# Three reorderings in an eight-layer kernel: bias rows, Mamba's gates, and the way of queries and keys through memory

## The chip, the cores and the metric

One core of a Trainium2 chip runs the whole kernel in one launch. The metric is the device time of one execution, in microseconds (us). Engines: TensorE (PE, with its weight loads PEld), VectorE (DVE), ScalarE (ACT), GpSimd (POOL), and SyncE (SP), which here only issues DMAs.

## The reference

Input x is 4 sequences of 256 positions with 256 features, float32. Eight residual layers follow, each on a layer-normalized x (this is the reference cut to what the change touches):

```
x = x + rwkv(layernorm(x))
x = x + top1_moe(layernorm(x))      # 8 experts of 256x256, softmax gate, expert bias b
x = x + mamba2(layernorm(x))
x = x + top1_moe(layernorm(x))      # the same weights
x = x + attention_a(layernorm(x))   # 16 heads of 16, 4 key groups
x = x + top4_moe(layernorm(x))      # 32 experts, silu(gate) * up, down
x = x + attention_b(layernorm(x))   # the same form, with an ALiBi bias
x = x + top4_moe(layernorm(x))

# top1_moe:  out = (onehot * gate) @ (x @ W[e].T + b[e])
# mamba2:    gate, hBC, dt = split(x @ in_proj.T);  hBC = silu(conv4(hBC));  dt = softplus(dt + bias)
#            y = chunked state-space scan(hBC, dt);  out = (norm * rms(y * silu(gate))) @ out_proj.T
```

## The kernel before, in words

Each engine has its own instruction list, written out by hand layer by layer; between the lists stand semaphores, and every engine works strictly in order. Tokens are 8 tiles of 128 (`TILES`), two tiles (a `pair`) to a sequence. `X` holds the residual stream. `claim` (L301) lets TensorE wait until the bank of PSUM that it takes is free.

**Sorted expert layers** (`moe0`, L529, layers MOE0 and MOE0B). Tokens are sorted by expert into 15 blocks of 128 rows (`NB0`). POOL gathers the rows of a block from DRAM into one of 8 buffers (L1835). TensorE turns block j+1 (L563), ScalarE copies it to SBUF (L1025), TensorE multiplies block j with its expert's weights (L596), VectorE copies the product out (L1438), SP stores it (L2031). When all are stored POOL gathers each tile's rows back (L1841) and VectorE adds them, times the gate, to `X` (L1460, `add_pair`). The bias is separate: `cmb`, the one-hot table times the gate, is turned by eight small transposes (L577), copied by ScalarE (L1016) and multiplied with the 8x256 biases, one product of two passes per tile (L584); VectorE adds it to `X` (L1429) and `add_pair` waits for that. Before, four tiles' biases stand ahead of the blocks, the other four each behind one of blocks 0 to 3, on TensorE and VectorE alike.

**Mamba** (`mamba`, L604, L1031, L1463). Per sequence b: `conv(b)` on TensorE makes the six channel chunks (L618) into banks 2 to 4 or 5 to 7, ScalarE scales by the last tap and adds the bias (L1041), VectorE adds three more taps in 18 instructions (`taps(b)`, L1477), ScalarE applies SiLU (`convolved`, L1047). `gates(b)` makes the gate's products in banks 0 and 1 (L627), ScalarE's SiLU takes them out (L1054). `dt_proj` (L723) is 32 small products. TensorE's order before is conv(0), gates(0), conv(1), gates(1), conv(2), gates(2), dt, conv(3), gates(3); between conv(b) and gates(b) stand the transposes of the next pair (L467). VectorE starts the softplus chain of dt (L1488 to L1506) behind taps(1), waits in it twice for ScalarE (L1065 to L1069, behind the last gates), and then makes taps(3). Only then can the loop over heads start in full (`head_work`, `mixing`, L1542).

**Attention** (`attention`, L728, L1123, L1574, L1893; DMAs in `stack`, L1997). Queries and keys of one sequence come out of TensorE with (head, feature) in the partitions and go to SBUF in float32 (L1136, L1147). `split` (L428, L423 to L426) takes each apart into three bf16 parts: keys, then query half 0, then half 1, then values. VectorE does it for sequence 0 of a layer, POOL for the others. SP stores the parts to DRAM (`k_parts`, `q_parts`, L2004, L2007) and loads them back six times each (L2015, L2018) with the 16 features in partitions and all heads side by side, so that one bf16 product sums all pairs of parts. The stored order is (part, head, feature, position): a load gathers runs of 256 positions, 512 bytes. TensorE's first score of a sequence (L788) waits for all twelve loads. For seq >= 2 SP waits for the heads two sequences back ahead of the key loads. The next sequence's stores wait for all loads of this one.

The lines of the code that set the order of SP's queue and of the first score:

```
sp.wait_ge(as_["kparts"], seq + 1)                              # L2003, then the key store
for c in range(DC): sp.wait_ge(as_["qparts"], DC*seq + c + 1)   # L2005, each with its query store
sp.wait_ge(k_out, 16 * (seq + 1))                               # L2009, then six key loads
sp.wait_ge(q_out, 16 * DC * (seq + 1))                          # L2016, then six query loads
if i == 0: pe.wait_ge(qk_in, 16 * 2 * len(SLOTS_Q) * (seq + 1)) # L782, TensorE
```

Of the kernel before, what the change touches and what calls it, by code (L numbers as in the profile page):

```python
# [31 lines left out]
E0 = 8  # L32
# [26 lines left out]
def build(nc, a, out):  # L59
    with ExitStack() as ctx:  # L60
# [214 lines left out]
        q_d = nc.dram_tensor("q_parts", [PARTS, HEADS, HD, T], BF16, kind="Internal").ap()  # L275
        k_d = nc.dram_tensor("k_parts", [PARTS, NG, HD, T], BF16, kind="Internal").ap()
# [8 lines left out]
        qk_in = sem("qk_in")  # L285
# [142 lines left out]
        def split(queue, eng, steps, r, b):  # L428
# [3 lines left out]
            if seq >= 1:  # L432
# [4 lines left out]
                       q_rest[rows_, cols_]).then_inc(as_["kparts"], 1)  # L437
            for c in range(DC):
# [19 lines left out]
        def _(pe):  # L458
# [70 lines left out]
            def moe0(layer):  # L529
# [38 lines left out]
                for j in range(NB0):  # L568
# [3 lines left out]
                    cols0.append(nc.tensor.snap(e * D, min_val=0, max_val=(E0 - 1) * D))  # L572
                pe.wait_ge(m0["cmb"], r + 1)
# [12 lines left out]
                for t in range(TILES // 2):  # L586
                    bias(t)
                turn_rows(0)
                for j in range(NB0):
                    n = r * NB0 + j  # L590
                    if j + 1 < NB0:
                        turn_rows(j + 1)
                    pe.wait_ge(m0["xbT"], n + 1)
                    p = claim(pe, 2 + j % 2, ("y0", n), (m0["yb"], n + 1))
                    for c in range(DC):
                        ins = mm(p[:, 0:D], xbT0[:, j % 2, c, :], f0_w[:, c, bass.ds(cols0[j], D)], start=(c == 0), stop=(c == DC - 1))  # L596
                    ins.then_inc(full[2 + j % 2], 1)
                    if j < TILES // 2:
                        bias(TILES // 2 + j)
# [4 lines left out]
            def mamba():  # L604
# [123 lines left out]
            def attention(layer, start=None):  # L728
# [48 lines left out]
                def scores(j):  # L777
# [180 lines left out]
        def _(act):  # L958
# [33 lines left out]
            def moe0(layer):  # L992
# [20 lines left out]
                for k in range(2):  # L1013
# [17 lines left out]
            def mamba():  # L1031
# [26 lines left out]
                for b in range(B):  # L1058
# [11 lines left out]
                    if b >= 1:  # L1070
                        convolved(b - 1)
# [1068 lines left out]
```

## Time and profile before

| | us |
|---|---|
| median of 3 runs | 974.67 (971.94 to 976.14) |
| the profiled execution, its own time | 976.12 |
| its span, first to last instruction | 974.3 |
| TensorE busy / VectorE busy | 696.8 / 569.0 |
| ScalarE busy / POOL busy | 374.6 / 391.3 |
| share of the chain that ended last: PE, DVE, issue, DMA, ACT, POOL | 49, 24, 9, 6, 5, 5% |
| mean clock granted to TensorE | 0.807 |

Times in the trace count from the span's start. A row of the timeline is start, duration, engine, line, operation, written tile <- read tiles, shapes and the count of merged instructions; in brackets is how long the engine was idle before it and what ended that. A clock of 1.00 is 2.4 GHz, 0.50 is 1.2 GHz. The layers follow each other: sorted experts 1 with its blocks from 98 to 134, Mamba's convolutions from 145, its head loop from 208, sorted experts 2 from 311 to 348, attention A from 358, expert layer from 500, attention B from 648, expert layer from 790.

### The profile page before, as it was taken

Reading aid. Unit: us, or ns where it says so; the run is one execution under the profiler, and the core shown is the slowest. Engines: PE = TensorE matmul, PEld = TensorE weight load, DVE = VectorE, ACT = ScalarE, POOL = GpSimd, SP = SyncE. Lnnn points to the kernel's source line nnn. Section 1 sums busy time; section 2 is a strip of 40 time slices with the busy share of each in tenths; the row PEclk is TensorE's granted clock in tenths of the full one; section 3 lists DMA queues with packets and bytes.
Section 4 is the critical chain, followed back from the end, with each engine's and each line's share of the span. In section 5 each row is a group of like instructions: output and inputs, shape, how many; then the busy total and the mean of one; then the engine's idle time right before and its main releaser. Section 6 shows DMA issues by size and latency. Waiting matters only on the chain.

```text
span 974.3 us, 18641 instructions
## 1 busy us (share of the span) xinstructions
PE 696.8 (72%) x5528; PEld 555.7 (57%) x5528; DVE 569.0 (58%) x1678; ACT 374.6 (38%) x1124; POOL 391.3 (40%) x532
## 2 busy tenths in 40 slices
PE   3574959858775955898864999735898864999800
PEld 2453545536554634787752888623788752888700
DVE  6996247376674244776857444354878857444432
ACT  2212114552221113775721555303667730555400
POOL 4411531054532443330006666375721006666374
PEclk9796579979985577997965999957989965999955
DMA  8000330000000326678100555437333000555443
GB/s 320 16 22 22 93 103 12 0 1 1 11 23 27 103 86 108 179 186 159 34 23 28 175 181 182 136 102 137 79 43 57 24 23 23 162 183 183 146 118 97
DMA packets 69451, 87.87 MB, mean 90 GB/s; under 512 B 10064, under 2 KB 59992, under 8 KB 68260
## 3 DMA queue, kind: packets, MB, share of 16 engines
q1 hardware_dynamic: 57136, 46.06, 18.0%
q0 software_dynamic: 11424, 31.21, 11.2%
q10 hardware_dynamic: 800, 9.44, 3.3%
q8 instruction: 51, 0.84, 0.4%
q14 instruction: 40, 0.33, 0.1%
HBM read 56.78 MB, written 29.88 MB: 89 GB/s over the span
## 4 chain that ended last, share of the span: by engine, by line
PE 49%; DVE 24%; issue 9%; DMA 6%; ACT 5%; POOL 5%; SPq 1%; DVEq 0%; POOLq 0%; ACTq 0%
PE bank L925 9%; PE bank L938 6%; PE bank L596 4%; PE bank L908 3%; POOL early L1941 3%; PE bank L618 2%; DMA early<-grouped_y,slot 2%; PE bank L799 2%; PE bank L817 2%; PE bank L666 2%; PE bank L771 2%; ACT late L1171 2%; PE bank L584 2%; DVE st L1267 2%; DVE early L1701 2%
## 5 line engine op out<-in xcount | busy, mean ns | idle before, releaser
L1928 POOL DMA_INDIRECT late<-normed_x,tok x128 | 121.2, 947 | 64.5 <-PE bank L908 58.4
L1800 POOL TENSOR_TENSOR rstd<-ve,neghalf 128x2 f32<-128x2 f32 (+1 forms) x28 | 21.4, 763 | 228.0 <-DVE ve L1272 227.6
L925 PE MATMUL bank<-arena,late 128*128 x512 | 109.9, 338 | 0.0
L1731 DVE TENSOR_TENSOR late<-late,bank 128x96 f32<-128x96 f32 x128 | 32.5, 254 | 109.5 <-ACT late L1231 109.5
L1598 DVE TENSOR_TENSOR late<-bank,late 128x384 f16<-128x384 f32 x128 | 71.0, 555 | 30.3 <-ACT late L1171 30.1
L1225 ACT ACTIVATE late<-bank 128x256 f32<-128x256 f32 x128 | 49.1, 383 | 94.7 <-PE bank L908 94.7
L925 PEld LDWEIGHTS bank<-arena,late 128*128 128x128 f32 x512 | 82.5, 195 | 4.1 <-issue 1.2
L799 PE MATMUL bank<-mats,late 128*128 128x128 f32 x384 | 73.6, 306 | 15.2 <-ACT late L1163 11.4
L467 PE MATMUL bank<-mats,xn 128*128 128x128 f32 x128 | 29.8, 352 | 72.4 <-DVE xn L1277 56.4
L817 PEld LDWEIGHTS bank<-vt,late 128*128 128x128 f16 x1920 | 68.7, 98 | 18.9 <-issue 15.7
L817 PE MATMUL bank<-vt,late 128*128 128x17 bf16 x1920 | 68.7, 172 | 14.8 <-DVE late L1613 14.3
L1941 POOL DMA_INDIRECT early<-grouped_y,slot x64 | 60.9, 952 | 42.9 <-DMA grouped_y<-late 24.3
L938 PE MATMUL bank<-arena,late 96*128 x256 | 76.7, 382 | 0.0
L1171 ACT ACTIVATE late<-bank 128x384 f16<-128x384 f32 x128 | 63.7, 497 | 28.9 <-PE bank L799 28.5
L965 ACT ACTIVATE xT<-bank 128x256 f32<-128x256 f32 x64 | 23.9, 387 | 105.8 <-PE bank L467 105.2
L467 PEld LDWEIGHTS bank<-mats,xn 128*128 128x128 f32 x128 | 17.7, 177 | 79.5 <-DVE xn L1277 42.9
L1163 ACT ACTIVATE late<-bank,nmax 128x256 f32<-128x256 f32 x128 | 61.1, 477 | 0.0
L1764 DVE SCALAR_TENSOR_TENSOR X<-early,wts,X 128x256 f32<-128x256 f32 x64 | 32.1, 502 | 47.6 <-DMA early<-grouped_y,slot 46.0
L1162 ACT ACTIVATE late<-bank,nmax 128x128 f32<-128x128 f32 x128 | 47.4, 371 | 31.3 <-DVE nmax L1593 28.9
L799 PEld LDWEIGHTS bank<-mats,late 128*128 128x128 f32 x384 | 45.4, 157 | 23.6 <-ACT late L1163 17.0
L908 PE MATMUL bank<-mats,late 128*128 128x128 f32 x256 | 51.0, 281 | 9.6 <-DMA late<-normed_x,tok 9.6
L1736 DVE COPY late<-bank 128x256 f32<-128x256 f32 x128 | 54.3, 424 | 2.3 <-PE bank L938 1.1
(289 smaller groups left out, 1703.9 us busy)
## 6 DMA issues: line engine op xcount, KB each, us to landing
grouped_y<-late SPq DMA_DIRECT2D x143, 128.0 KB, 1.9
early<-q_parts SPq DMA_DIRECT2D x48, 128.0 KB, 4.9
arena<-in_gu_w ACTq DMA_DIRECT2D x4, 1536.0 KB, 7.3
normed_x<-xn SPq DMA_DIRECT2D x32, 128.0 KB, 1.8
q_parts<-late SPq DMA_DIRECT2D x16, 192.0 KB, 2.4
arena<-in_dn_w ACTq DMA_DIRECT2D x2, 1536.0 KB, 11.2
late<-normed_x,tok POOLq DMA_INDIRECT x143, 2.8
early<-in_f_w SPq DMA_DIRECT2D x1, 2048.0 KB
```

Of the source, the lines that this page charges most:

```text
L799: ins = nc.tensor.transpose(p[:, c * P:(c + 1) * P], pexp[:, n % 3, c * P:(c + 1) * P], ident)
L817: ins = mm(bank[bk][:, lo:lo + VW], w[:, n % 3, c * P:(c + 1) * P], vt[:, seq % 3, l, h * NG + g, :], start=(k == 0), stop=(k == len(todo) ...
L908: ins = nc.tensor.transpose(bank[k][:, i * P:(i + 1) * P], xb[:, c % 4, i * P:(i + 1) * P], ident)
L925: ins = mm(bank[2 + k][:, 0:2 * FI], xbT[:, k, i, :], gu_w[:, i, bass.ds(e, 2 * FI)], start=(i == 0), stop=(i == DC - 1))
L938: mm(bank[6 + k][:, 0:D], hT[:, k, :], dn_w[:, bass.ds(e, D)], start=True, stop=True).then_inc(s["down"], 1)
L1163: nc.scalar.activation(pexp[:, n % 3, P:3 * P], p[:, P:3 * P], ACT.Exp, bias=nmax[:, n % 4, 1:2]).then_inc(as_["exp"], 1)
L1171: nc.scalar.activation(p_hi[:, n % 3, :], filled_bank(("turn", n))[:, 0:3 * P], ACT.Copy).then_inc(as_["hi"], 1)
L1225: nc.scalar.activation(xbT[:, k, :, :], bank[k][:, 0:D].rearrange("p (c n) -> p c n", c=DC), ACT.Copy).then_inc(s["xbT"], 1)
L1598: V.tensor_tensor(p_lo[:, n % 3, :], filled_bank(("turn", n))[:, 0:3 * P], p_hi[:, n % 3, :], ALU.subtract).then_inc(as_["lo"], 1)
L1736: V.tensor_copy(yb[:, c % NXB, :], bank[6 + k][:, 0:D]).then_inc(s["yb"], 1)
L1928: G.indirect_dma_start(out=xb[:, j % NXB, :], out_offset=None, in_=xn_d[:], in_offset=bass.IndirectOffsetOnAxis(ap=tok[:, j:j + 1], axis=0 ...
L1941: G.indirect_dma_start(out=yg[:, i % NYG, :], out_offset=None, in_=yg_d[:], in_offset=bass.IndirectOffsetOnAxis(ap=slot[:, i:i + 1], axis= ...
```

## The change

It is one patch with these parts:

1. `moe0`: the transposes of `cmb`, ScalarE's two copies of them and all eight bias products and additions move behind the 15 blocks, on TensorE, ScalarE and VectorE.
2. Behind them VectorE's additions, statistics and normalizations are interleaved tile by tile (`add(layer, tiles)` takes the place of `add_pair`).
3. Mamba: TensorE's order becomes conv(0), conv(1), gates(0), conv(2), dt, conv(3), gates(1), gates(2), gates(3). ScalarE follows it, with dt's exponential and logarithm ahead of gates(1). VectorE starts dt's chain behind the first of three rounds of taps(2).
4. Attention: `split` gives its first part to `split_keys`; in the layer behind the second sorted layer VectorE calls that ahead of the additions of tiles 6 and 7. `q_parts` becomes (part, half, feature, head, position) and `k_parts` (part, feature, head, position), so that a load of half the heads is one run of 4 KB (keys: 2 KB) per partition; the columns of the weights are put in that order on the host. SP's order becomes: key store, query half 0 store, six key loads, six loads of half 0, query half 1 store, six loads of half 1. TensorE waits for half 1 at the ninth head, with a semaphore of its own (`q_in`).

```
 def moe0(layer):                       # TensorE
-    (8 transposes of cmb; bias(0) to bias(3); bias(4 + j) behind block j)
     turn_rows(0)
     for j in range(NB0): ...
+    (8 transposes of cmb)
+    for t in range(TILES):
+        bias(t)
                                        # VectorE
-    add_pair(layer, 0)
+    add(layer, pair(0))
     ln_stats(layer + 1, pair(0))
-    add_pair(layer, 1)
+    add(layer, [2])
     ln_norm(layer + 1, pair(0))
+    add(layer, [3])
     ln_stats(layer + 1, pair(1))
-    add_pair(layer, 2)
+    add(layer, [4])
     ln_norm(layer + 1, pair(1))
+    add(layer, [5])
     if attention_next(layer):
-        add_pair(layer, 3)
+        split_keys(dve, V, steps, 0, 0)
+        add(layer, pair(3))
         attention(layer + 1, start=0)

 def mamba():                           # TensorE
     for b in range(B):
+        if b == B - 1:
+            for t in range(TILES):
+                dt_proj(layer, t)
         conv(b)
         if b + 1 < B:
             turn_pair(layer, b + 1)
+        if b == 1:
+            gates(0)
+    for b in range(1, B):
         gates(b)
-        if b == B - 2:
-            for t in range(TILES):
-                dt_proj(layer, t)
                                        # ScalarE
-        gates(b)
-        if b == B - 1:
-            (exponential of a_log, exponential and logarithm of dt)
-        if b >= 1:
+        if b == 1:
+            gates(0)
+        if 1 <= b < B - 1:
             convolved(b - 1)
+    (exponential of a_log, exponential and logarithm of dt)
+    gates(1)
+    convolved(B - 2)
+    gates(2)
+    gates(3)
     convolved(B - 1)
                                        # VectorE
     taps(1)
+    taps(2, range(1))
     (dtr, sp_neg)
-    taps(2)
+    taps(2, range(1, TAPS - 1))

 def scores(j):                         # TensorE
     if i == 0:
         pe.wait_ge(qk_in, 16 * 2 * len(SLOTS_Q) * (seq + 1))
+    if i == HEADS // DC:
+        pe.wait_ge(q_in, 16 * len(SLOTS_Q) * (seq + 1))

 def stack(layer):                      # SP
     sp.wait_ge(as_["kparts"], seq + 1)
-    sp.dma_start(k_d.rearrange("l h d t -> (h d) l t"), ...).then_inc(k_out, 16)
-    for c in range(DC):
-        sp.wait_ge(as_["qparts"], DC * seq + c + 1)
-        sp.dma_start(q_d[:, c * HEADS // DC:(c + 1) * HEADS // DC]...).then_inc(q_out, 16)
+    sp.dma_start(k_d.rearrange("l d h t -> (d h) l t"), ...).then_inc(k_out, 16)
+    sp.wait_ge(as_["qparts"], DC * seq + 1)
+    sp.dma_start(q_d[:, 0]..., qk_part[:, :, 0:T]).then_inc(q_out, 16)
     sp.wait_ge(k_out, 16 * (seq + 1))
     ...
     for i, l in enumerate(SLOTS_K):
-        sp.dma_start(Ks[...], k_d[l].rearrange("h d t -> d h t")).then_inc(qk_in, 16)
-    sp.wait_ge(q_out, 16 * DC * (seq + 1))
+        sp.dma_start(Ks[...], k_d[l]).then_inc(qk_in, 16)
+    sp.wait_ge(q_out, 16 * (DC * seq + 1))
     for i, l in enumerate(SLOTS_Q):
-        sp.dma_start(Qs[...][..., :, :], q_d[l].rearrange("h d t -> d h t")).then_inc(qk_in, 16)
+        sp.dma_start(Qs[...][..., 0:half, :], q_d[l, 0]).then_inc(qk_in, 16)
+    sp.wait_ge(as_["qparts"], DC * seq + 2)
+    sp.dma_start(q_d[:, 1]..., qk_part[:, :, T:2 * T]).then_inc(q_out, 16)
+    sp.wait_ge(q_out, 16 * (DC * seq + 2))
+    for i, l in enumerate(SLOTS_Q):
+        sp.dma_start(Qs[...][..., half:HEADS, :], q_d[l, 1]).then_inc(q_in, 16)
```

(Lines in round brackets stand for the statements that they name. Where `split` was called for attention, `split_keys` and `split` are called one behind the other.)

## Rows read from the trace of the kernel before

**Rows 1.** The chain of waits, first sorted layer: start us, us, what, line, count
```profile
99.11 1.87 PE bank L577 x8
...
100.97 3.71 PE bank L584 x8
...
109.81 1.71 PE bank L596 x4
...
111.52 1.15 PE bank L584 x2
...
113.28 1.71 PE bank L596 x4
```

**Rows 2.** Timeline, first sorted layer: start us, us, engine, line, what, count, [idle before]
```profile
100.10 0.95 POOL L1835 DMA_INDIRECT late<-normed_x,tok  x1 [0.30 <-issue]
...
131.46 2.05 PE L596 MATMUL bank<-early,late 128*128 x8
...
136.45 0.95 POOL L1841 DMA_INDIRECT late<-grouped_y,slot  x1 [12.87 <-DMA grouped_y<-late]
...
139.27 0.48 DVE L1460 SCALAR_TENSOR_TENSOR X<-late,gate,X 128x256 f32<-128x256 f32 x1 [5.30 <-DMA late<-grouped_y,slot]
```

**Rows 3.** Timeline, second sorted layer
```profile
311.87 1.11 POOL L1835 DMA_INDIRECT arena<-normed_x,tok  x1 [11.38 <-DVE tok L1425]
...
353.37 0.49 DVE L1460 SCALAR_TENSOR_TENSOR X<-arena,gate,X 128x256 f32<-128x256 f32 x1 [5.37 <-DMA arena<-grouped_y,slot]
```

**Rows 4.** Windows, TensorE: stretch, length, busy (count), clock, DMA share, GB/s
```profile
105.00:119.50 14.50, 14.25 (x34) 0.50 0.38 109
123.00:133.50 10.50, 10.50 (x55) 0.98 0.39 126
133.60:137.00 3.40, 0.00 (x0) 1.00 0.23 77
332.70:338.00 5.30, 5.30 (x16) 0.50 0.30 99
```

**Rows 5.** Timeline, Mamba's convolutions, gates and first head
```profile
165.41 3.70 PE L627 MATMUL bank<-early,xT 128*128 128x512 f32 x8 [0.79 <-ACT xT L965]
...
168.95 5.49 PE L618 MATMUL bank<-xT,early 128*128 128x256 f32 x24
...
179.35 3.63 PE L723 MATMUL bank<-early,xT 128*128 128x8 f32 x32
...
183.02 0.22 DVE L1488 TENSOR_TENSOR late<-bank,rows 128x64 f32<-128x64 f32 x1 [11.99 <-PE bank L723]
...
194.38 0.20 DVE L1494 TENSOR_SCALAR late<-late 128x64 f32<-128x64 f32 x1 [3.87 <-ACT late L1067]
...
197.19 7.08 DVE L1477 SCALAR_TENSOR_TENSOR arena<-bank,mb_conv,arena 128x255 f32<-128x255 f32 x18
...
206.49 1.28 ACT L1090 ACT_TABLE_LOAD   x1
...
208.55 3.51 DVE L1542 SCALAR_TENSOR_TENSOR arena<-arena,late 128x128 f32<-128x128 f32 x8 [0.39 <-ACT arena L1100]
```

**Rows 6.** Timeline, start of the first attention layer (SPq issues DMAs)
```profile
361.72 0.38 ACT L1136 ACTIVATE late<-bank 64x256 f32<-64x256 f32 x1 [2.06 <-PE bank L748]
...
365.62 0.69 SPq L2004 DMA_DIRECT2D k_parts<-late  x1
...
372.13 2.88 SPq L2018 DMA_DIRECT2D early<-q_parts  x6
...
380.58 0.29 PE L788 MATMUL bank<-early 96*128 96x128 bf16 x1 [9.29 <-DMA early<-q_parts]
```

**Rows 7.** Windows: length, PE, PEld, DVE, ACT, POOL busy, PEclk, DMA, GB/s
```profile
2.50:4.00 1.50, 0.00 (x0) 0.00 (x0) 0.43 (x1) 0.00 (x0) 0.00 (x0) 1.00 0.89 304
375.00:379.00 4.00, 0.00 (x0) 0.00 (x0) 0.00 (x0) 0.00 (x0) 3.65 (x8) 0.63 1.29 122
```

**Rows 8.** Timeline, TensorE, start of the second attention layer
```profile
671.47 0.23 PE L788 MATMUL bank<-early 102*128 102x128 bf16 x1 [3.21 <-DMA early<-q_parts]
```

More of the change, by code:

```diff
@@ L426, in take_apart, with split_keys @@
             return eng.tensor_tensor(parts[2], rest, parts[1], ALU.subtract)
-        def split(queue, eng, steps, r, b):
+        def split_keys(queue, eng, steps, r, b):
             seq = r * B + b
@@ L437, in split @@
                        q_rest[rows_, cols_]).then_inc(as_["kparts"], 1)
+        def split(queue, eng, steps, r, b):
+            seq = r * B + b
             for c in range(DC):
@@ L572, in moe0 @@
                     cols0.append(nc.tensor.snap(e * D, min_val=0, max_val=(E0 - 1) * D))
+                turn_rows(0)
+                for j in range(NB0):
+                    n = r * NB0 + j
+                    if j + 1 < NB0:
+                        turn_rows(j + 1)
+                    pe.wait_ge(m0["xbT"], n + 1)
+                    p = claim(pe, 2 + j % 2, ("y0", n), (m0["yb"], n + 1))
+                    for c in range(DC):
+                        ins = mm(p[:, 0:D], xbT0[:, j % 2, c, :], f0_w[:, c, bass.ds(cols0[j], D)], start=(c == 0), stop=(c == DC - 1))
+                    ins.then_inc(full[2 + j % 2], 1)
                 pe.wait_ge(m0["cmb"], r + 1)
@@ L1026, in moe0 @@
                                          ACT.Copy).then_inc(m0["xbT"], 1)
+                for k in range(2):
+                    act.wait_ge(*filled(("cmbT", r, k)))
+                    half = slice(k * TILES // 2, (k + 1) * TILES // 2)
+                    nc.scalar.activation(cmbT[:, half, :],
+                                         filled_bank(("cmbT", r, k))[0:E0, :].rearrange("p (t n) -> p t n", n=P),
+                                         ACT.Copy).then_inc(m0["cmbT"], 1)
                 if attention_next(layer):
@@ L1452, in moe0, with add @@
                     ln_stats(layer + 1, pair(2))
-            def add_pair(layer, b):
+            def add(layer, tiles):
                 r = 0 if layer == MOE0 else 1
                 yg0 = buffers0[r][3]
-                for t in pair(b):
+                for t in tiles:
                     dve.wait_ge(m0["biased"], r * TILES + t + 1)
@@ L1465, in mamba, with taps @@
                 heads = "p (t h) -> p t h"
-                def taps(b):
-                    for k in range(TAPS - 1):
+                def taps(b, rounds=range(TAPS - 1)):
+                    for k in rounds:
                         sh = k + 1
@@ L1481, in mamba @@
                 taps(0)
-                add_pair(MOE0, 3)
+                add(MOE0, pair(3))
                 ln_stats(layer, pair(3))
@@ L1616, in attention @@
                 if start is not None:
+                    if layer == ATTB:
+                        split_keys(dve, V, steps, r, start)
                     split(dve, V, steps, r, start)
@@ L1898, in attention @@
                     if start >= 1:
+                        split_keys(pool, G, steps, r, start)
                         split(pool, G, steps, r, start)
@@ L1905, in attention @@
                         ln_pow(layer, pair(b))
+                    split_keys(pool, G, steps, r, b)
                     split(pool, G, steps, r, b)
@@ L1997, in stack @@
             def stack(layer):
+                half = HEADS // DC
                 for b in range(B):
```

59 lines of the change are left out of this document (21 added, 38 removed).

## The prediction

> **What bounds the kernel now.** Eight layers run strictly one after another, so a gain in one layer passes on whole unless the next waits on something else. I read the chain of waits first, which says what ends last; then the timelines of the five places the change touches; then the windows, for TensorE's clock. In the first sorted layer the chain is TensorE alone: eight transposes of the gate table 1.87 us, four bias rows 3.71, and then per block products 1.71, a bias row 1.15 and 0.61 of transposes, so 3.47 while biases are mixed in and 2.32 without one [rows 1]. The gather for block 1 is issued at 100.10, that for block 0 1.5 before it and 13 more like it 1.25 apart; a gather lands 2.8 after its issue (136.45 to 139.27), and the last product ends at 133.51 [rows 2]. So the rows of block 0 are there near 101.4 while TensorE turns the one-hot table and makes four bias rows, and more rows are there than it can use. The windows show why the blocks are slow: the clock is 0.50 (1.2 GHz) for all of 105 to 119.5, TensorE busy throughout, and is up only from about 123. After it, 55 matmuls take 10.5 us; at six per block that is 1.1 per block [rows 4].
>
> **Bias rows behind the blocks, first layer.** Removed ahead of the blocks: eight small transposes and four bias rows; removed between them: four more. Block 0 is then turned at 101.4 and block 1 at 102.9, after which TensorE runs without gaps, since rows come every 1.25 and a slow block costs 2.32. Products start at about 103.5. When does the clock rise? The same mix of transposes and products brought it up by 123 in the first layer, 3.5 us after the last bias row, and in the second only after 338, 5.3 us after it [rows 4]. I take 108.5, the slower of the two. Then 5.0/2.32 = 2.2 blocks are slow and 12.8 cost 1.1: the end is 103.5 + 5.0 + 14.1 = 122.6 instead of 133.5, a gain of 10.9. Bounds: rising at 107 gives 121.9, and gathers (issue of the 15th near 116.4, plus 2.8, plus two blocks' work) do not allow much less than 121.5; not rising at all gives 137.8.
>
> The biases themselves are not removed, so what hides them? From the last product to the first addition 5.76 us pass today (block stored, POOL's first gather, its landing) [rows 2]. At full clock the added tail is: first four transposes 0.5, ScalarE's copy and hand-over 0.9, eight bias rows 3.7, VectorE's last addition 0.5: 5.6. It just fits; I cost it at nothing. At 1.2 GHz it is 0.9, 0.9, 8 x 0.93 and 0.5 [rows 1], thus 9.7, and 3.9 would stick out. From 133.6 to 137 the clock is still full though TensorE is idle [rows 4], so most of this tail runs fast. VectorE's eight bias additions move behind its copies, ahead of the first expert addition; they are paced by TensorE and are in this tail. ScalarE's two copies move behind its block copies, where nothing else waits.
>
> **Second layer.** The same: gather 0 at 311.87, products from 316.7 (block 1's rows, then its transposes), clock up at 322.0, so 2.3 slow blocks and 12.7 x 1.1 = 14.0: end 336.0, first addition 341.8 instead of 353.37 [rows 3]. Gain 11.6.
>
> **Additions tile by tile.** The normalization of pair 0 no longer stands behind tile 3's addition, which waited for its gather; the reciprocal roots were ready 0.1 earlier. 0.1 in each layer, 0.2 together.
>
> **Mamba, in the old time base.** Today VectorE finishes the taps of sequence 1 at 171.03 and idles 11.99 us for the dt projection, which stands behind sequence 2's gates, and again 3.87 for ScalarE's exponential behind the last gates; the last taps start at 197.19 and end at 204.27 [rows 5]. New order: gates(0) moves behind conv(1); conv(2) follows near 167.6 to 172.9, each of gates 3.70 and conv 5.4 [rows 5]. Sequence 2's first tap round is limited by ScalarE and ends near 174.8. dt (3.5) ends near 177.0, since it waits for the last pair's transposed copy: VectorE's two small steps end at 177.4, the other two rounds (2/3 of 7.08) at 182.2. conv(3) ends at 182.4, ScalarE's scaling 183.4, a table load of 1.28 and two short exponentials 185.0. The small chain costs 2.8 as now (194.38 to 197.19); last taps 187.9 to 195.0. Today's tail from there to the first head product is 4.3 (204.27 to 208.55), set by ScalarE with a table load at 206.49 [rows 5]. The new tail is longer: gates 1 to 3 now stand on ScalarE between the logarithm and the last SiLU. After the logarithm ScalarE reloads its SiLU table and drains three pairs of gates, paced by TensorE's 3.7 a pair, to near 196.5; then SiLU 1.6, copies 0.8, table 1.28, exponentials 0.7: 200.9. Gain 7.6. Bounds: 3 if the gates tail slips by another pair and a bit; 9.2 if the tail stays as it is. Queue check: TensorE holds both gate banks until ScalarE drains them, at worst 2.4 us at a time; POOL's decay masks start once the dt chain ends, as now.
>
> **Keys and queries, first attention.** Keys are in SBUF at 362.1 (361.72 + 0.38) but VectorE splits them only after two additions; moved ahead of these, their parts are done at 363.4 instead of 365.6, query half 0 at 365.8, half 1 at 367.3 instead of 368.5. SP stores the keys at 365.62, then issues 6 key loads and, from 372.13, 6 query loads in 2.88, 0.48 each; the first score waits until 380.58, 9.29 us of idle TensorE [rows 6]. New SP queue: key store, half-0 store, key loads 366.7 to 369.5, half-0 loads to 372.2, landing near 373.9 (2 after the last issue begins). Score 0 at 373.9: 6.7 earlier. TensorE's idleness shrinks to about 2.6, so its clock should not fall as it does within 375 to 379, mean 0.63 [rows 7]: the first heads, slow until 386 today, take some 0.7 less. Sum 7.4. Added: six more issues, and a store that waits for half 1 behind the half-0 loads: issued 372.2, landed 374.5, loads to 377.3, landed 379.6. Head 8 wants it at 373.9 + 7.5 = 381.4: slack 1.8. The next sequence's stores start then, as early as now. POOL's splitting of the next sequence waits for this store's landing some 3 us longer, and its values are due 16 heads later. From sequence 2 on the store also waits for the heads two sequences back; POOL wants it ten heads (over 10 us) later, and it takes about 8: nothing.
>
> Piece length: today's query loads of 512-byte pieces move 122 GB/s with the engines at 1.29 of their share, x in 1 KB pieces moves 304 at 0.89 [rows 7]. Half 0 is 0.39 MB: 3.2 us at 122 GB/s against 2.7 of issuing. If pieces stay short it lands 0.8 later, if long SP's issuing binds. I take long. By the Trainium skill, page DMA: Bandwidth & Descriptors, section Specifications, 512 bytes already reach line rate, so the new layout would bring nothing; by that rule the sum would be 0.8 smaller, but the trace here disagrees with it.
>
> **Second attention.** The first score waits 3.21 us for query loads (until 671.47) [rows 8]. Half of the bytes at 122 GB/s is 3.2 us less, and the key and half-0 loads need not wait for the half-1 store, about 1 more: landing near 667.3. So the wait goes and TensorE's own queue is next, at 668.3. Gain 3.2, of which VectorE, busy from there on, passes on all. Bounds 2.5 and 4.5 (clock kept).
>
> **Sum.** 10.9 + 11.6 + 0.2 + 7.6 + 7.4 + 3.2 = 40.9. The profiled execution took 976.1 (span 974.3), 1.5 over the median of 974.7. Forecast 976.1 - 40.9 = 935.2.
>
> **Rivals.**
> B, the bias tail sticks out: the clock falls before it is done. +3.9 twice: 943.0. For: it fits to 0.2 us only. Against: the full clock while idle in rows 4.
> C, Mamba's tail on ScalarE eats the gain, 3 instead of 7.6: 939.8. For: two table loads and six gates there. Against: TensorE has the gates ready early.
> D, head 8 waits for the second query half in the first attention, by up to 3: 938.2.
> E, sooner: clock up after 3.5, tail of Mamba short: 930.
> F, the clock stays at 1.2 GHz through both sorted stages: ends at 137.8 and 351.0, tails 9.7, first additions at 147.5 and 360.7, later than now by 8.2 and 7.3. With the rest 976.1 + 15.5 - 18.4 = 973.2. Against: this mix did warm up twice.
> G, the slower side: as F, and the clock also stays low through Mamba's convolutions and gates. These cost 4 x 10.8 + 4 x 7.4 + 7 = 80 us from 145.5 on, plus 4.5 of tail: heads at 230, 21 later than now. 976.1 + 15.5 + 21 - 10.8 = 1001.8. It decides from where low clock there costs some 16 us more than I expect, about 32 us of it. Against: today's second convolution runs at 5.49, full speed [rows 5].
> That long pieces don't come about is in the sum's bounds.
>
> **How the numbers follow.** A (forecast, 930 to 940 alone) 0.58, B 0.12, C 0.12, D 0.06, E 0.07, F 0.03, G 0.02. The likeliest is 935.2. Range 927 to 947: E's low end with 9.2 in Mamba and 4.5 in the second attention, up to B with C. 0.5% is 4.9 us, about what a measurement of this kernel can tell from no change: faster A to E, 0.95; same F, 0.03; slower G, 0.02.
>
> **What would show it.** Last sorted products near 122.6 and 317 (336.0 less the 18.6 gained before), clock at 1.00 six us after the first product, no VectorE idle between bias additions and the first expert addition; VectorE's dt wait near 2 us instead of 12; last taps followed by no long idle; first score 2.6 us after the last value product in the first attention and none in the second. Wrong would be: bias products at 0.50 with expert additions behind them, ScalarE's gates as the last releaser before the head loop, or idle TensorE before the ninth head's score.

## The result and the profile after

The changed kernel took 942.05 us (median of 4; 938.15 to 946.07) beside 974.39 before: ratio 0.967, interval 0.962 to 0.972. Measured again it took 938.58 (934.77 to 941.22) beside 974.21: 0.963, 0.960 to 0.965. The forecast was 935.2, range 927 to 947. The first profile of after is of the slowest of its runs (946.07), so both profiles stand in the table, which cuts the span at ten events. The rows below are of the first profile where nothing else is said.

| stretch | before | after | after, second profile | forecast of the change |
|---|---|---|---|---|
| first gather to first expert addition | 40.67 | 29.39 | 30.60 | -10.9 |
| to Mamba's first convolution | 6.20 | 6.02 | 6.07 | -0.1 |
| to the first head product | 63.08 | 61.06 | 61.41 | -7.6 |
| to the first gather of sorted layer 2 | 103.32 | 108.51 | 105.51 | 0 |
| to its first expert addition | 41.50 | 32.22 | 29.33 | -11.6 |
| to the first attention's first score | 27.21 | 21.20 | 21.92 | -6.8 |
| to the first gather of the expert layer | 147.28 | 142.63 | 141.37 | -0.7 |
| to the second attention's first score | 143.61 | 141.13 | 140.71 | -3.2 |
| to the first gather of the last layer | 149.87 | 150.36 | 150.82 | 0 |

**Sorted layers.** TensorE's timeline in after, first sorted layer (columns as in [rows 2]):

```profile
102.58 0.69 PE L567 MATMUL bank<-mats,late 128*128 128x128 f32 x2 [3.77 <-DMA late<-normed_x,tok]
...
121.08 2.05 PE L585 MATMUL bank<-early,late 128*128 x8
122.96 1.04 PE L592 MATMUL bank<-mats,cmb 128*8 128x128 f32 x8
124.24 3.72 PE L599 MATMUL bank<-f_b,cmbT 8*128 8x256 f32 x16 [0.24 <-ACT cmbT L1032]
```

The blocks start when their rows come and end at 123.1 instead of 133.5 [rows 1, 2]. The windows of TensorE in after (as [rows 4]) show where the clock rises and that it lasts through the tail, the work behind the last product:

```profile
107.00:109.00 2.00, 2.00 (x9) 0.69 0.49 135
111.00:123.00 12.00, 12.00 (x63) 1.00 0.68 197
123.00:128.00 5.00, 4.72 (x25) 1.00 0.22 68
```

In the second profile it does not last: the clock falls in the middle of the bias rows, with TensorE busy, and the tail takes 6.61 instead of 5.85.

```profile
126.00:127.00 1.00, 1.00 (x5) 0.79 0.00 0
127.00:128.00 1.00, 1.00 (x3) 0.50 0.00 0
```

In the second sorted layer of the first profile the tail stuck out, TensorE first, then VectorE:

```profile
331.32 5.09 PE L599 MATMUL bank<-f_b,cmbT 8*128 8x256 f32 x16 [0.24 <-ACT cmbT L1032]
```

```profile
336.45 0.42 DVE L1441 TENSOR_TENSOR X<-bank,X 128x256 f32<-128x256 f32 x1 [0.43 <-PE bank L599]
336.79 0.97 DVE L1473 SCALAR_TENSOR_TENSOR X<-arena,gate,X 128x256 f32<-128x256 f32 x2
```

The bias rows took 5.09 instead of 3.72, at a mean granted clock of 0.72 from 331.3 to 336.4, and the first addition stands right behind the last bias addition, with no wait for the gather: 6.58 from the last product instead of 5.83. TensorE had stood still 1.80 ahead of the last block, for one late gather.

**Mamba.** TensorE in before, convolution 3:

```profile
182.84 5.57 PE L618 MATMUL bank<-xT,early 128*128 128x256 f32 x24
```

TensorE in after, from the last pause ahead of gates 0 to the other gates; then VectorE, then two of the table loads on ScalarE:

```profile
151.85 0.76 PE L471 MATMUL bank<-mats,xn 128*128 128x128 f32 x4 [2.09 <-DVE xn L1289]
152.76 5.30 PE L630 MATMUL bank<-early,xT 128*128 128x512 f32 x8 [0.15 <-ACT xT L973]
...
163.81 4.61 PE L729 MATMUL bank<-early,xT 128*128 128x8 f32 x32
168.27 7.94 PE L621 MATMUL bank<-xT,early 128*128 128x256 f32 x24
...
182.46 8.83 PE L630 MATMUL bank<-early,xT 128*128 128x512 f32 x16 [2.62 <-ACT arena L1062]
```

```profile
168.46 0.23 DVE L1502 TENSOR_TENSOR late<-bank,rows 128x64 f32<-128x64 f32 x1 [3.12 <-PE bank L729]
...
178.96 0.20 DVE L1508 TENSOR_SCALAR late<-late 128x64 f32<-128x64 f32 x1 [5.37 <-ACT late L1077]
...
181.78 7.08 DVE L1490 SCALAR_TENSOR_TENSOR arena<-bank,mb_conv,arena 128x255 f32<-128x255 f32 x18
192.18 0.29 DVE L1544 TENSOR_TENSOR arena<-bank,mats 128x128 f32<-128x128 f32 x1 [3.32 <-PE bank L657]
...
196.06 3.51 DVE L1556 SCALAR_TENSOR_TENSOR arena<-arena,late 128x128 f32<-128x128 f32 x8 [0.39 <-ACT arena L1112]
```

```profile
176.25 1.01 ACT L1049 ACTIVATE arena<-bank,mb_conv 64x256 f32<-64x256 f32 x2 [0.85 <-PE bank L621]
177.28 1.28 ACT L1075 ACT_TABLE_LOAD   x1
...
178.69 0.24 ACT L1077 ACTIVATE late<-late 128x64 f32<-128x64 f32 x1
178.95 1.28 ACT L1079 ACT_TABLE_LOAD   x1
```

The 11.99 wait for dt [rows 5] is 3.12, as the change wants. But the gates of sequence 0 take 5.30 instead of 3.70, convolution 3 takes 7.94 instead of 5.57, and VectorE waits again, 5.37 instead of 3.87, for an exponential that stands on ScalarE behind the copies of this slow convolution. Until ScalarE has drained them, TensorE cannot refill the banks of the gates: it stops for 2.62, and behind that the clock falls a third time, in the gates of sequences 2 and 3. TensorE's window there:

```profile
183.00:187.00 4.00, 4.00 (x7) 0.57 0.00 0
```

**Attention.** SP's queue and the first score in after:

```profile
349.86 0.38 SPq L2026 DMA_DIRECT2D q_parts<-late  x1
350.74 2.72 SPq L2033 DMA_DIRECT2D early<-k_parts  x6
353.51 2.73 SPq L2036 DMA_DIRECT2D early<-q_parts  x6
356.28 0.42 SPq L2038 DMA_DIRECT2D q_parts<-late  x1
```

```profile
357.99 0.29 PE L796 MATMUL bank<-early 96*128 96x128 bf16 x1 [4.64 <-DMA early<-q_parts]
```

Half 1's store stands behind half 0's loads; the first score waits 4.64 instead of 9.29 [rows 6]. The second attention's has no wait left [rows 8].

### The profile page after: what moved, and what is told of

It reads as the page before. It is cut to its first block, busy times and chain, and to the rows that moved or that the text cites. A ratio compares the mean times of both kernels' runs of the same rounds, so it can differ in the third digit from the quotient of the medians.

```text
span 944.2 us, 18697 instructions
## 1 busy us (share of the span) xinstructions
PE 691.8 (73%) x5528; PEld 553.9 (59%) x5528; DVE 572.1 (61%) x1678; ACT 374.2 (40%) x1124; POOL 392.3 (42%) x532
## 4 chain that ended last, share of the span: by engine, by line
PE 48%; DVE 24%; issue 9%; POOL 7%; ACT 6%; DMA 5%; SPq 1%; DVEq 0%; ACTq 0%; POOLq 0%
PE bank L933 10%; PE bank L946 6%; PE bank L916 3%; POOL early L1959 3%; PE bank L585 2%; PE bank L807 2%; PE bank L777 2%; DMA early<-grouped_y,slot 2%; PE bank L621 2%; PE bank L672 2%; PE bank L825 2%; ACT late L1183 2%; DVE early L1717 2%; PE bank L940 2%; ACT late L1175 2%
## 5 line engine op out<-in xcount | busy, mean ns | idle before, releaser
L933 PE MATMUL bank<-arena,late 128*128 x512 | 110.1, 339 | 0.0
L807 PE MATMUL bank<-mats,late 128*128 128x128 f32 x384 | 70.9, 297 | 13.5 <-ACT late L1175 12.9
L1175 ACT ACTIVATE late<-bank,nmax 128x256 f32<-128x256 f32 x128 | 61.1, 477 | 0.0
L1780 DVE SCALAR_TENSOR_TENSOR X<-early,wts,X 128x256 f32<-128x256 f32 x64 | 32.3, 504 | 47.2 <-DMA early<-grouped_y,slot 45.6
L916 PE MATMUL bank<-mats,late 128*128 128x128 f32 x256 | 51.0, 281 | 8.1 <-DMA late<-normed_x,tok 8.1
L807 PEld LDWEIGHTS bank<-mats,late 128*128 128x128 f32 x384 | 43.4, 151 | 22.6 <-ACT late L1175 19.9
```

Source lines behind the costliest of these rows:

```text
L807: ins = nc.tensor.transpose(p[:, c * P:(c + 1) * P], pexp[:, n % 3, c * P:(c + 1) * P], ident)
L916: ins = nc.tensor.transpose(bank[k][:, i * P:(i + 1) * P], xb[:, c % 4, i * P:(i + 1) * P], ident)
L933: ins = mm(bank[2 + k][:, 0:2 * FI], xbT[:, k, i, :], gu_w[:, i, bass.ds(e, 2 * FI)], start=(i == 0), stop=(i == DC - 1))
L1175: nc.scalar.activation(pexp[:, n % 3, P:3 * P], p[:, P:3 * P], ACT.Exp, bias=nmax[:, n % 4, 1:2]).then_inc(as_["exp"], 1)
```

## Experiments

Each was timed beside the kernel before. "Front" is the stretch from Mamba's first convolution to the first head product, "loop" the one behind it to the second sorted layer's first gather; both are of the one profiled run.

| kernel | median (range), us | ratio to before, interval | front | loop |
|---|---|---|---|---|
| before (medians 974.21 to 975.78) | | | 63.08 | 103.32 |
| bias rows alone | 953.96 (952.67 to 956.33) | 0.977, 0.974 to 0.980 | 62.59 | 102.98 |
| Mamba alone | 972.2 (961.31 to 975.66) | 0.995, 0.991 to 0.998 | 56.89 | 107.30 |
| attention alone | 962.99 (961.26 to 967.7) | 0.988, 0.984 to 0.991 | 63.27 | 101.97 |
| after with Mamba's old order | 943.17 (939.96 to 945.18) | 0.966, 0.963 to 0.969 | 64.03 | 105.60 |
| after, again | 938.58 (934.77 to 941.22) | 0.963, 0.960 to 0.965 | 61.41 | 105.51 |
| wide dt products | 934.15 (931.85 to 936.72) | 0.960, 0.958 to 0.962 | 58.43 | 102.33 |
| short pieces | 938.63 (933.78 to 940.69) | 0.962, 0.959 to 0.965 | 61.26 | 105.50 |
| whole queries | 948.76 (944.06 to 951.65) | 0.974, 0.971 to 0.977 | 61.63 | 105.62 |
| wide, exponentials first | 929.35 (927.63 to 934.26) | 0.953, 0.950 to 0.955 | 53.07 | 102.37 |
| the same, gates 0 in the old place | 927.72 (924.86 to 930.68) | 0.951, 0.948 to 0.954 | 49.19 | 103.72 |
| the same, split bias additions | 932.65 (927.11 to 936.02) | 0.957, 0.954 to 0.960 | 50.50 | 102.32 |
| gates 0 in the old place, dt narrow again | 928.02 (926.43 to 930.11) | 0.952, 0.950 to 0.954 | 49.76 | 105.57 |

### The parts alone

Parts 1 and 2 of the diff on the kernel before (without the early key split, which belongs to part 4).

> The kernel before with the bias rows behind the blocks in both sorted layers and the tile-wise additions (parts 1 and 2 of the change), nothing else. If the two stages are worth by themselves what the trace of after shows (11.4 and 10.0 of blocks, tails of +0.1 and +0.75, additions 0.2): about 20.5 to 21.5 us faster than before, and Mamba's stretch (first convolution to first head product) stays 63.1 and its head loop 103.3. Rival: if it is the new sorted stage that leaves TensorE with a lower clock in Mamba, then this kernel shows the slow head loop too (106 or more) and gains only 13 to 16.

It gained 21.05, and its loop is 102.98: the new sorted stages alone don't slow Mamba. The profile held something else, in the first attention. TensorE's timeline and the windows of all engines (PE, PEld, DVE, ACT, POOL busy, clock, DMA share, GB/s) of this kernel:

```profile
430.50 0.30 PE L798 MATMUL bank<-mats,late 128*128 128x128 f32 x1
434.58 0.58 PE L798 MATMUL bank<-mats,late 128*128 128x128 f32 x2 [3.78 <-issue]
```

```profile
430.00:432.00 2.00, 0.80 (x19) 0.61 (x16) 1.88 (x6) 1.50 (x5) 0.00 (x0) 1.00 0.68 147
432.00:434.00 2.00, 0.00 (x0) 0.00 (x0) 0.00 (x0) 0.00 (x0) 0.00 (x0) 0.80 0.00 0
```

Between the first and the second of three transposes that no semaphore parts, TensorE stands still 3.78, everything else runs dry, and the clock falls. The kernel before has the same stall:

```profile
452.03 0.30 PE L799 MATMUL bank<-mats,late 128*128 128x128 f32 x1
455.84 0.59 PE L799 MATMUL bank<-mats,late 128*128 128x128 f32 x2 [3.51 <-issue]
```

So the expectation below for part 4, which reads it as a wait for sequence 3's loads, named the wrong cause.

Part 3 alone:

> The kernel before with the new order in Mamba alone (part 3). The prediction's sum says 7.6 faster (3 to 9.2). Theory clock: the 32 narrow dt products ahead of the last convolution, between idle stretches of TensorE, let the clock fall; then the granted clock is below 1.00 somewhere from the first dt product to the gates, convolution 3 takes over 6.5 instead of 5.5, first convolution to first head product shortens by 1 to 3 only, and the head loop is 103 to 109: in all from 2 faster to 4 slower. Rival order: the clock stays 1.00 (as before) and the kernel is 6 to 9 faster; the low clock of after was then chance of that execution.

It gained 2.8 by the medians and 5.4 by the ratio (1.9 to 8.9), in a wide scatter: three of twelve runs below 963, the rest 968 to 975.7. The front is 6.2 shorter, near the 7.6 of the sum and more than the 1 to 3 of the clock theory, though convolution 3 took 8.58; the loop is 4.0 longer. The profiled run is one of the slower (972.2), so the loop of a fast one isn't seen. TensorE's window behind dt, and its rows at the gates of sequence 0:

```profile
172.00:180.00 8.00, 8.00 (x43) 0.69 0.00 0
```

```profile
161.52 0.76 PE L467 MATMUL bank<-mats,xn 128*128 128x128 f32 x4 [2.09 <-DVE xn L1284]
162.43 3.70 PE L627 MATMUL bank<-early,xT 128*128 128x512 f32 x8
```

The pause of 2.09 is that of after, yet the gates behind it run at full clock. So do the gates of sequences 2 and 3 behind the later pause of 2.62, at a clock of 1.00 where after has 0.57:

```profile
191.00:195.00 4.00, 4.00 (x11) 1.00 0.00 0
```

That is 1.6 and 1.7 of the 4.2 by which this front is shorter than after's. So neither pause always brings the clock down; the convolution behind dt was slow all the same.

Part 4 alone:

> The kernel before with part 4 alone: stored order by position, half loads, key parts split first. Trace of after: score 0 of the first attention 6.0 earlier, 4.65 inside the first attention (the wait of its sequence 3 for loads, 450.7 to 459.8 before, is gone), 2.4 at the second attention: 13 faster. Rival sum of the prediction: 7.4 + 3.2 = 10.6, the 4.65 being nothing but chance in the profile of before.

12.0 faster. Unlike what the expectation says, this kernel does not split the key parts first: VectorE splits them behind the additions, as before. Its key loads still begin 14.57 behind the first expert addition, after's 13.95 and 14.61, before's 16.02: the early split brings next to nothing, 0 and 0.6, since SP waits for query half 0's parts ahead of the key loads.

The interval, 8.6 to 15.8, holds both the 13 and the 10.6; that the profile has no stall of the kind above speaks for the first. Separately the three parts give 21.05 + 2.8 + 12.0 = 35.9; together, in the second measurement, 974.21 - 938.58 = 35.6, in the first 32.3. They add up as far as Mamba's share, 1.9 to 8.9, lets one say.

Parts 1, 2 and 4 without 3:

> After with Mamba's old order restored (parts 1, 2 and 4 only). Theory clock: Mamba's part is worth -2 in its front and +5 in the head loop, so this kernel is as fast as after or up to 4 faster: 938 to 943, with first convolution to first head product near 63 and head loop near 103. Rival order: Mamba's part is worth its 7.6, then this kernel is 946 to 950 and has the low clock in the head loop as after.

943.17, ratio 0.966, against 0.963 and 0.967 for after: beside the other parts Mamba's is worth between -1 and 3, and the intervals overlap. The front is 64.03, about as expected; the loop is 105.60 and not 103, and convolution 3 took 7.26, so a slow convolution 3 and a long loop occur in the old order too.

### Queries and keys: length or order

After, unchanged, beside the next three:

> The changed kernel once more, unaltered, beside the three that follow, and a second profile of it. Theory clock: the low clock in Mamba is the rule in this order of work: convolution 3 over 6.5, and the head loop with two or more stretches below 0.80 in its first 45 us, first head product to the first block product of the second sorted layer over 111 (113.1 in the first profile; 108.4 to 110.5 in four kernels with the old order). Rival chance: at least one of these is back at its old size. Time 938 to 946.

Convolution 3 took 8.10, so that part of the theory is the rule. The other part fails: from the first head product to the first block product it is 110.1, inside the 108.4 to 110.5 of the old order. TensorE's windows behind dt and in the head loop:

```profile
168.00:172.00 4.00, 4.00 (x14) 0.50 0.00 0
202.00:212.00 10.00, 8.74 (x39) 0.83 0.00 0
```

Short pieces: the stored order of before, everything else as after (the edit for the queries; the keys and the weights' columns go back in the same way).

```
-q_d = nc.dram_tensor("q_parts", [PARTS, DC, HD, HEADS // DC, T], ...)
+q_d = nc.dram_tensor("q_parts", [PARTS, HEADS, HD, T], ...)
-sp.dma_start(Qs[...][..., 0:half, :], q_d[l, 0])
+sp.dma_start(Qs[...][..., 0:half, :], q_d[l, 0:half].rearrange("h d t -> d h t"))
```

> After with the stored order of before (part, head, feature, position), so that loads gather 512-byte runs, but with the new order of stores and half loads. Theory length (prediction): at the first attention half 0 lands 0.8 later; at sequence 3 of the first attention, where the loads meet the expert weights, the 4.7 wait comes back in part (2 to 4.7), since the short pieces take 1.29 of the engines' share; at the second attention 0.5 to 1: 2 to 6 slower than after. Rival order: the waits left with the halves, because only half of the queries must be there for a first score; then this kernel equals after within 1.5, and shows no wait at sequence 3.

938.63 against 938.58: no difference, and no stall. The windows (PE busy, clock, DMA share, GB/s) while half 0 comes, first of short pieces, then of after's second profile (key loads begin at 346.27 and 346.62):

```profile
352.00:354.00 2.00, 0.10 (x2) 0.50 0.61 166
```

```profile
352.00:354.00 2.00, 0.07 (x1) 0.50 0.63 174
```

With half loads, runs of 4 KB move what runs of 512 bytes move, at about the rate at which SP issues them (half a microsecond for 64 KB).

Whole queries: the new stored order with SP's old order (TensorE's and SP's waits for `q_in` go too).

```
+sp.dma_start(q_d[:, 1]..., qk_part[:, :, T:2 * T]).then_inc(q_out, 16)   # ahead of the key loads
-sp.dma_start(Qs[...][..., 0:half, :], q_d[l, 0]).then_inc(qk_in, 16)
-(store of half 1, its wait, six loads of half 1)
+sp.dma_start(Qs[...].rearrange("d (c h) t -> d c h t", c=DC), q_d[l].rearrange("c d h t -> d c h t")).then_inc(qk_in, 16)
```

> After with the new stored order (runs of 4 KB and 2 KB) but with SP's order of before: both query halves stored ahead of the key loads, six loads of whole queries, one wait. Theory length alone: the loads are issued as before and land sooner by the transfer only; first attention's first score 3 to 4.5 later than in after (half 1's parts are done 1.5 later, and twice the bytes), sequence 3 without its wait, second attention 0 to 1.5 later: 3 to 6 slower than after. Rival: length is worth all of it, the same time as after within 1.5.

10.2 slower than after, more than expected: first expert addition to first score 26.67 instead of 21.92, the first score having waited 8.97, and 0.5 to 1.5 more in each of the three stretches behind it. Without the new order and its halves the first scores do not come forward. The stall, though, is absent here as well.

With loads of whole queries the length does show. The windows while they come, first of this kernel, then of before:

```profile
354.00:358.00 4.00, 0.00 (x0) 0.66 1.07 134
374.00:378.00 4.00, 0.00 (x0) 0.75 1.23 122
```

Long runs move a tenth more and take less of the engines, but the rate stays near that of before: most of the 122 GB/s was not the price of short runs.

### Mamba: the clock, ScalarE's queue, the place of the gates

Wide dt products, on after: TensorE makes 64 columns where 8 are read.

```
-ins = mm(bank[7][:, t * MH:(t + 1) * MH], xcols(t)[:, c, :], mb_in[:, c, MPROJ - MH:MPROJ], ...)
+ins = mm(bank[7][:, t * 64:(t + 1) * 64], xcols(t)[:, c, :], mb_in[:, c, MPROJ - 64:MPROJ], ...)
-filled_bank(("dt",))[:, 0:TILES * MH].rearrange(heads, h=MH)
+filled_bank(("dt",))[:, :].rearrange(heads, h=64)[:, :, 64 - MH:64]
```

> After with dt's 32 products 64 columns wide instead of 8 (the last 64 columns of the projection; VectorE reads the last 8 of each). Theory clock, narrow products: TensorE is dense in columns through dt, the clock stays 1.00 in convolution 3 (5.5 instead of 7.9) and in the gates, the last taps end some 2.5 earlier and the first head product comes 56 to 58 after the first convolution instead of 61: 2.5 to 5 us faster than after. Rival idle gaps: what lets the clock fall are the pauses of TensorE ahead of dt and between the gates, not the width; then the clock falls as in after, and with dt no shorter the time is that of after within 1.5, or slower by up to 3 if the wide products take longer than 3.6 together.

4.4 faster than after, as the theory says. Timeline and windows of TensorE:

```profile
164.39 3.68 PE L729 MATMUL bank<-early,xT 128*128 128x64 f32 x32
167.91 5.54 PE L621 MATMUL bank<-xT,early 128*128 128x256 f32 x24
```

```profile
168.00:172.00 4.00, 4.00 (x20) 1.00 0.00 0
...
198.00:208.00 10.00, 8.73 (x50) 1.00 0.00 0
```

Eight times the columns cost nothing here (3.68), and the clock stays up behind them and in the first part of the head loop. The 5.40 of gates 0 behind the 2.08 pause remain.

Exponentials first, on top of that, on ScalarE alone:

```
+if b == B - 1:                                   # ahead of conv(3)'s copies
+    activation(a_row, a_log, Exp); activation(sp_e, sp_neg, Exp)
+if b == B - 1 and i == 2: activation(sp_l, sp_u, Ln)   # ahead of its last two copies
-(the same three behind conv(3))
```

> The kernel with wide dt products and, on ScalarE, the two exponentials ahead of convolution 3's copies and the logarithm ahead of its last two. Theory ScalarE: in the new order of Mamba the term that was mis-sized is ScalarE's queue: the exponential of dt stands behind convolution 3's copies (in the kernel with wide products dt's small chain waits 2.95 for it, till 176.21), so the last taps start late and the drains of the gates too. Then the taps start 2.5 to 3.5 earlier, and the first head product comes 54 to 56 after the first convolution instead of 58.4: 2.5 to 4 us faster than with wide products alone (934.15), some 930 to 932. Rival TensorE: the head loop waits for the gates of sequences 2 and 3, which TensorE's clock paces; they do not move, and the gain is 0 to 1.

4.8 faster (the two ran on different chips; by the ratios 0.960 and 0.953 it is 7), front 53.07 instead of 58.43, more than expected. TensorE's pause of 2.62 ahead of the gates is gone as well, and they run at a clock of 1.00. ScalarE's queue was a bound, and the rival falls.

Gates of sequence 0 back behind convolution 0:

```
-if b == 1: gates(0)
+if b == 0: gates(0)
```

> As the one before, and gates of sequence 0 back behind convolution 0, where they stood before the change. Theory fill: there they fill TensorE's wait for the rows of the third pair (2.09 idle in after), the clock has no reason to fall at 150 to 156, and convolution 2 and dt come some 3 earlier, of which VectorE passes on 1 to 3: first head product 52 to 55 after the first convolution, 1 to 3 us faster. Rival: convolution 1 and the second taps come 3.7 later, and VectorE passes that on: 0 to 2 slower than with the gates behind convolution 1, as the change has it.

The front is 3.9 shorter and the loop of this profile 1.4 longer; the time falls by 1.6, with overlapping intervals. As far as the front goes, the change had moved this step to where it costs. 927.72, ratio 0.951, is the lowest time of the study, not told apart from 929.35 above or 928.02 below.

Split bias additions, on top:

```
-for t in range(TILES): biased(t)
-add(layer, pair(0))
+for t in range(TILES // 2): biased(t)
+add(layer, pair(0))
+for t in range(TILES // 2, TILES): biased(t)
```

> As the one before, and in the sorted layers VectorE's last four bias additions behind the first two expert additions. Theory tail (rival B of the prediction, in small): the bias tail sticks out by 0.1 to 1.0 a layer (last product to first addition 5.79 to 6.84 in the seven kernels with bias rows behind, 5.76 and 5.83 before); now the first addition waits for the gather alone, 5.7 to 5.85 in both layers, and the kernel is 0 to 1.5 faster. Rival: the bias products themselves run late, the second pair's additions then wait as long as the first did, and nothing is gained (within 0.5).

Slower: 932.65 against 927.72, and the intervals of the ratios do not meet. VectorE in this kernel:

```profile
128.36 0.48 DVE L1477 SCALAR_TENSOR_TENSOR X<-late,gate,X 128x256 f32<-128x256 f32 x1 [2.18 <-DMA late<-grouped_y,slot]
...
130.03 1.41 DVE L1443 TENSOR_TENSOR X<-bank,X 128x256 f32<-128x256 f32 x4
131.36 0.74 DVE L1281 BATCH_NORM_STATS2 st<-X 128x6 f32<-128x256 f32 x2
```

The first addition comes 5.74 and 5.80 behind the last product, as expected. But the four other bias additions, which the wait for the gather had covered, now stand ahead of the statistics: from the addition to the convolution 7.42 instead of 6.12, and 1.2 more to the first score. The profile is of the fastest of the six runs (927.11), so it does not show where the 4.9 of the medians goes; these two stretches are the ones seen to be longer.

Last, the fastest kernel with narrow dt products:

> The fastest kernel so far (wide dt products, exponentials first, gates of sequence 0 behind convolution 0; 927.72) with dt's products 8 columns wide again. Theory clock, narrow products: the clock falls right behind dt also in this order, in which TensorE has no pause from convolution 2 to the head loop; convolution 3 takes 6.5 to 8 instead of 5.54, the gates behind it start that much later, the first head product comes 51 to 54 after the first convolution instead of 49.2, and the kernel is 2 to 5 slower, 930 to 933. Rival pauses: without the pause ahead of dt the clock does not fall with narrow products either, convolution 3 takes 5.5, and the time is 926 to 929.

928.02: the rival holds, and my theory in its simple form falls. Its timeline:

```profile
159.76 3.64 PE L729 MATMUL bank<-early,xT 128*128 128x8 f32 x32
163.26 5.57 PE L621 MATMUL bank<-xT,early 128*128 128x256 f32 x24
```

Here the nearest pause of TensorE is 1.05, ahead of convolution 2, and the narrow products leave the clock up, as in the kernel before (5.57 there too). In after's order they are not innocent either, since widening them alone brought it back. This kernel differs from after in the place of the gates and of the exponentials, so no run changes the pause alone.

## Why the prediction was right, and where not

The range held, in part by luck. Of the 40.9, 976.1 - 946.1 = 30.0 came between the two profiled executions and 35.6 between the medians of the second measurement. In that measurement's profile the front of Mamba fell 5.9 short and the head loop lost 2.2, while the stretch behind the first score gave 5.9 where 0.7 was forecast, by the end of a stall that the prediction does not name. Term by term:

- **Bias rows, 22.7 with the additions: right.** Alone 21.05. The clock rose near 108 in the first profile and near 109.5 in the second, where 108.5 was taken, and products ended at 123.1 in both, for 122.6. The second layer gained 12.2 in the second profile and 9.3 in the first; the rest there is a late gather and the tail. Rival B happened in small, and by its own mechanism, the clock that falls before the bias rows are done: in the ten profiles with all bias additions together behind the blocks, last product to first expert addition is 5.75 to 6.88, against 5.76 and 5.83 before: up to 1.1 more, not 3.9.
- **Mamba, 7.6: mis-sized, and this is the step that failed most.** The front gained 2.0 and 1.7. The sum took "each of gates 3.70 and conv 5.4", full-clock durations, for a new order of work, from windows that show the clock only in the old order. Counted from the first convolution, dt ended at 33.4 instead of 31.5 (gates 0 at 5.30 behind a pause of 2.09), convolution 3 at 41.2 instead of 36.9, the last taps began at 46.8 instead of 42.4, and the first head product came at 61.1 instead of 55.4. So 4.4 of the 5.7 were lost ahead of the last taps, and 1.3 in the tail from their end to the head product, 7.2 instead of 5.9, where the gates of sequences 2 and 3 ran at half clock for part of the way (8.83 for the two; with a full clock, in Mamba alone, they took 7.1 and the tail 5.5). Three runs show the parts, each on top of the one before: wide dt products give back 3.0 of the front, ScalarE's exponentials ahead of the copies 5.4, and the gates of sequence 0 in their old place 3.9.

  The sum had ScalarE's queue in the right order and priced it; what it missed is that this order ties dt's chain to the convolution's end, so that every slow microsecond of TensorE passes on. The clock at the gates is not fixed by the order: Mamba alone, with the same pauses, kept it and had a front of 56.9. Rival C (939.8) named the tail; its 3 is close to what came, but the tail it named is only 1.3 of what was lost.
- **The head loop, 0: wrong.** 5.2 and 2.2 longer in the two profiles of after, while TensorE was busy 7.9 and 2.9 longer in it at a mean clock of 0.79 and 0.83 instead of 0.88. With Mamba's new order and narrow dt products it is 105.5 to 108.5 in six profiles, with wide ones 102.3 to 103.7 in four, with the old order 102.0 to 105.6 in four. The clock dips at changing places; why they fall where they do is open, and the new order alone is not the reason, since one kernel of the old order has 105.6 too.
- **First attention, 7.4: about right, by an error on each side.** First score 6.0 and 5.3 earlier instead of 6.7, with 4.64 of wait left instead of 2.6. The 0.7 and 1.4 were lost ahead of the key loads, which begin 13.95 and 14.61 behind the first expert addition where 13.3 (366.7 - 353.37) was taken: query half 0's parts, for which SP waits there, are not as early as forecast. The clock did fall, to 0.50 for the first 6 us of scores, so the 0.7 that was forecast for the first heads did not come. The stretch behind it gave 4.6 and 5.9, of which no step foresaw more than that 0.7: most of it is the stall of 3.51 in before, with the slow clock after it. All three kernels with part 4 left out have it (3.51, 3.78, 2.76), none of the eleven others. Short pieces in the new order lack it, and so do long ones in the old order. Attention alone lacks it without the early key split. No single piece of part 4 is in all eleven, and what ends the stall is open.
- **"I take long": wrong for the halves.** Short pieces cost nothing there. The 122 GB/s of [rows 7] was taken for the price of 512-byte runs; half 0's loads move the same in either form, and whole loads in 4 KB runs move 134. Since the sum charged only 0.8 to that choice, it hurt little. The rule of the Trainium skill (page DMA: Bandwidth & Descriptors, section Specifications: 512 bytes reach line rate) was set aside there; by that rule the two kernels are equal, and the runs with half loads agree, 938.63 and 938.58.
- **Second attention, 3.2: about right.** 2.5 and 2.9, and the wait is gone. **Rival D:** no score but a first one waits for queries. Of **E** the clock rose sooner in one profile, but Mamba's tail was not short. **F and G** did not occur.

## What to carry to other kernels

A duration taken from a trace holds its clock: when steps move on TensorE, price them at both levels, and price what hangs on them. Before a small result is hurried, look at which queue hands it on: moving the exponential ahead of six copies took 5.4 off the front, widening the 32 products that feed it 3.0. And test a layout and an order of transfers apart: here the order brought the first scores forward and the layout next to nothing, and a gain of 4 to 6 came with neither of them in particular.

## What the runs showed of the hardware

- A product of 8 columns and one of 64 take the same here: 32 of them 3.64 and 3.68 at full clock.
- In the new order with its pause of 2.09, narrow products went with a fall to 0.50 behind them in five kernels (convolution 3 at 7.94 to 8.58) and wide ones did not in two (5.54). Narrow ones without that pause did not in one (5.57), but in the old order, with pauses of only 0.79, convolution 3 took 5.57 in two kernels and 7.26 in two. So the width is shown to matter in one order; the pause is not shown, and no rule follows from these runs.
- The clock can fall while TensorE is busy: between 126 and 127 in the second profile of after, in the middle of the bias rows, with TensorE busy for all of 125 to 129.
- TensorE can stop for 2.8 to 3.8 between two instructions that nothing parts, with no transfer under way for part of it, in three kernels of fourteen, in the same part of the first attention (3.51, 3.78 and 2.76). The profile calls it issue.
- A table load of ScalarE costs 1.28 and next to nothing more: the function ahead of the one at 178.95 ends at 178.93 in after, and the next starts at 180.24. By the Trainium skill (page ScalarE: Activation LUTs, section What ACT_TABLE_LOAD costs) each switch also drains for about 1.38; the trace does not agree, since 1.31 pass between the two functions.
